# Two query tiles issued in turn in the values' matmuls of a cross-attention block

## What was changed

The tiles of a call are taken in pairs, (0, 1) and (2, 3). Within a pair the two tiles' matmuls alternate: the same product of the same 128 rows for one tile, then for the other. What stood behind each tile (`after`: transposes) now stands behind its pair, what stood ahead of each tile (`before`: waits) ahead of its pair, and the two tiles' counts of `v_used` come one matmul apart. `group_values` and the last calls are not edited: they still hand in their hooks for q = 0 to 3.

```diff
-                for q in range(NT):
-                    if before:
-                        before(q)
+                for pair in ((0, 1), (2, 3)):
+                    for q in pair:
+                        if before:
+                            before(q)
                     for kt in range(4):
-                        ins = mm3(psum[:, PV_BANKS[dh][q], :], lambda h: pT[:, h, 4 * hb + kt, q * P:(q + 1) * P],
-                                  lambda h: half_rows((hi if h == 0 else lo)[u], kt), hb == 0 and kt == 0,
-                                  hb == 1 and kt == 3)
-                    ins.then_inc(v_used, 1)
-                    if after:
-                        after(q)
+                        for n, (a, b) in enumerate(((0, 0), (0, 1), (1, 0))):
+                            for q in pair:
+                                ins = nc.tensor.matmul(psum[:, PV_BANKS[dh][q], :],
+                                                       pT[:, a, 4 * hb + kt, q * P:(q + 1) * P],
+                                                       half_rows((hi if b == 0 else lo)[u], kt),
+                                                       start=hb == 0 and kt == 0 and n == 0,
+                                                       stop=hb == 1 and kt == 3 and n == 2, skip_group_check=True)
+                                if kt == 3 and n == 2:
+                                    ins.then_inc(v_used, 1)
+                    for q in pair:
+                        if after:
+                            after(q)
```

## What the kernel has to compute

```python
q = x @ wq.T; k_new = x @ wk.T; v_new = x @ wv.T
k = concatenate([ctx, k_new]); v = concatenate([ctx, v_new])
attn = softmax(q @ k.T / sqrt(1024))
x = x + (attn @ v) @ wo.T
...
```

## The kernel as it stood

| | before |
|---|---|
| median of 3 runs | 1248.84 us (1248.83 to 1251.44) |
| profiled execution | 1251.18 us, its span 1249.4 us |
| TensorE matmul busy | 1203.8 us (96%) |
| VectorE busy | 765.1 us (61%) |
| ScalarE busy | 499.9 us (40%) |
| mean granted TensorE clock | 0.987 |
| chain that ended last | TensorE 90%, VectorE 5%, ScalarE 2% |

### Profiler output for the unedited kernel

How to read it: one execution, slowest core, us unless ns; L and a number is a source line. 1 busy time by engine, 2 the same in 40 slices (tenths; PEclk the granted TensorE clock), 3 DMA queues, 4 the chain that set the end, 5 groups by cost and what they waited for, 6 DMA issues and landing times.

```text
span 1249.4 us, 14726 instructions
## 1 busy us (share of the span) xinstructions
PE 1203.8 (96%) x5874; PEld 1003.3 (80%) x5874; DVE 765.1 (61%) x1049; ACT 499.9 (40%) x717; POOL 85.6 (7%) x141
## 2 busy tenths in 40 slices
PE   6999999999999999999999999999999999999982
PEld 4888888878888888888888888888778888789971
DVE  5332258885765756747657567543455347788887
ACT  4321334454433532443435325402223225567761
POOL 3000000000000000000000000000010011413421
PEclk9999999999999999999999999999999999999995
DMA  5222021232142141331421421331423200100001
GB/s 206 73 98 99 1 101 60 109 135 102 35 169 101 39 164 68 102 125 45 145 92 36 166 102 68 136 116 53 173 79 113 90 35 34 34 1 18 19 1 34
DMA packets 16581, 105.45 MB, mean 84 GB/s; under 512 B 2432, under 2 KB 2560, under 8 KB 4736
## 3 DMA queue, kind: packets, MB, share of 16 engines
q1 hardware_dynamic: 16224, 104.48, 23.3%
q0 software_dynamic: 288, 0.02, 0.1%
HBM read 102.38 MB, written 2.11 MB: 84 GB/s over the span
## 4 chain that ended last, share of the span: by engine, by line
PE 90%; DVE 5%; ACT 2%; POOL 1%; issue 1%; DMA 0%; POOLq 0%; DVEq 0%; ACTq 0%
PE psum L1669 53%; PE psum L1813 23%; PE psum L2059 4%; PE psum L2043 2%; PE psum L1766 2%; PE psum L2010 1%; PE psum L2015 1%; PE psum L2020 1%; PE psum L1679 1%; PE psum L2023 1%; PE psum L1970 1%; PE psum L1704 0%; POOL slot L515 0%; ACT slot L571 0%; DVE xs L1538 0%
## 5 line engine op out<-in xcount | busy, mean ns | idle before, releaser
L1669 PE MATMUL psum<-slot,xT 128*128 128x512 f32 x1776 | 450.5, 391 | 0.9 <-issue 0.9
L1669 PEld LDWEIGHTS psum<-slot,xT 128*128 128x128 f32 x1776 | 332.6, 188 | 69.4 <-issue 1.3
L1669 PE MATMUL psum<-xT,slot 128*128 128x512 f32 x744 | 172.3, 392 | 0.6 <-POOL slot L515 0.6
L1813 PE MATMUL psum<-slot,qT 128*128 128x512 f32 x680 | 163.7, 392 | 2.3 <-DVE slot L1088 1.3
L1669 PEld LDWEIGHTS psum<-xT,slot 128*128 128x128 f32 x744 | 138.9, 188 | 30.0 <-POOL slot L515 1.0
L1813 PEld LDWEIGHTS psum<-slot,qT 128*128 128x128 f32 x680 | 126.5, 188 | 28.8 <-issue 3.3
L1813 PE MATMUL psum<-slot,qs 128*128 128x512 f32 x504 | 118.4, 390 | 0.0
L658 ACT CAST slot<-slot_raw 128x2048 fp32r<-128x2048 f32 x39 | 74.9, 1919 | 100.2 <-PE psum L1669 55.9
L1813 PEld LDWEIGHTS psum<-slot,qs 128*128 128x128 f32 x504 | 94.5, 188 | 19.6
L1669 PE MATMUL psum<-xslot,xT 128*128 128x512 f32 x240 | 93.6, 390 | 0.0
L1088 DVE TENSOR_TENSOR slot<-slot_raw,slot 128x2048 fp32r<-128x2048 f32 x39 | 89.0, 2287 | 4.8 <-ACT slot L658 3.6
(11 more groups left out here) (241 smaller groups left out, 1429.9 us busy)
## 6 DMA issues: line engine op xcount, KB each, us to landing
slot_raw<-in_keys_dram SPq DMA_DIRECT2D x25, 1024.0 KB, 4.7
slot_raw<-in_values_dram SPq DMA_DIRECT2D x17, 1024.0 KB, 4.8
xslot_raw<-in_values_dram SPq DMA_DIRECT2D x15, 1024.0 KB, 4.8
xslot_raw<-in_keys_dram SPq DMA_DIRECT2D x7, 1024.0 KB, 4.9
xres<-in_x_dram SPq DMA_DIRECT2D x8, 512.0 KB, 4.3
raw<-in_wq_dram SPq DMA_DIRECT2D x4, 1024.0 KB, 6.5
raw<-in_wk_dram SPq DMA_DIRECT2D x4, 1024.0 KB, 4.8
raw<-in_wv_dram SPq DMA_DIRECT2D x4, 1024.0 KB, 4.8
```

The source lines that it names most:

```text
L1669: ins = nc.tensor.matmul(dst, st(a), mov(c), start=first and n == 0, stop=last and n == 2, skip_group_check=shared)
L1813: ins = nc.tensor.matmul(psum[:, bank0 + m, :], q_part(f, a, c, m), half_rows(k_buf(g, (K_LO if b else K_HI)[f]), c), start=first and b == ...
```

## Timing with the edit

About level: a run takes 0.36% more time than it did.

| | before | after |
|---|---|---|
| median, taken side by side | 1251.44 us, 7 runs (1248.76 to 1252.2) | 1256.08 us, 7 runs (1253.71 to 1256.83) |
| ratio | 1 | 1.0036, 95% interval 1.0026 to 1.0047 |
| span of the profiled execution | 1249.4 us | 1254.6 us |
| TensorE matmul busy | 1203.8 us | 1206.0 us |
| mean granted TensorE clock | 0.987 | 0.985 |

The change makes the kernel 0.36% slower, some 4.5 us. The times of both kernels fall on two levels, 2.5 to 3 us apart in these runs, and none of these executions was a disturbed one: the kernel before at 1248.8 us (three runs) and 1251.4 to 1252.2 us (four), the changed one at 1253.7 to 1254.1 us (three) and 1256.1 to 1256.8 us (four).

A forecast was written before the change was run, and what follows sets the result against it. TensorE was taken as the limit in the values' calls. Waits of 1.4 and 1.8 us and some tenth for the result's transposes summed to 3.3 us; added to 1248.8 us, this gave 1252.1 us, between 1249.8 and 1254.5 us.

The forecast's parts named there:

- a neighbour in another PSUM bank starts no sooner: In the values' calls, matmuls alternating between banks still take 0.227 us each, so nothing was counted for the change's 1536 matmuls.
- the moved transposes cost nothing inside the walk through the groups: Inside the walk, the next product's 12 matmuls cover the copies, out 2.54 us after the transposes start: no loss.
- the last group's first call would start 1.4 us later: Last group, first values call: waiting for the last out_add takes 2.5 us, before 0.89 to 1.1; costs 1.4 us.
- its second call 1.8 us later: Behind the last group's first call, the wait for all low copies, hidden under tile 3 before, now shows 1.8 us.
- the transposes of the result add some tenth: At the end, the transposes of the result were to add some tenth of a us.
- the sum 1248.8 + 3.3 = 1252.1 us: Whole kernel: the time before, 1248.8 us, plus 3.3 us of added cost gives the expected 1252.1 us.
- the 3.3 us: Total added cost in the last group and at the end: 1.4 us, 1.8 us and some tenth.

## Afterwards

### Why the prediction came out on the right side but short

The prediction was 1252.1 us, between 1249.8 and 1254.5 us; measured were 1256.08 us, 3.98 us more and above that range.

The main cause: at the end of the cross-attention two waits of TensorE grow by 1.35 and 1.81 us, 3.2 us of the 4.5 us that the change costs. The transposes of the softmax weights that stood behind query tiles 0 and 2 now stand behind tiles 1 and 3, so no matmuls are left behind the second lot while ScalarE and VectorE copy its blocks out of PSUM. In the traced execution TensorE's clock also fell behind the first of these waits, for 1.6 us more. The order of the matmuls themselves has no part in it that the runs can tell: with the old order of the matmuls and only the transposes moved, the kernel took 1.0037 times the time of the kernel before, where the change took 1.0036 times.

- That a neighbour in another PSUM bank starts no sooner: right. It was read from the step between two tiles before, 0.68 us for three matmuls like all others. From the first group's values to those of the last group but one, with 1152 alternating matmuls in between, it took 511.35 us against 511.36, and with alternation there alone the kernel took 1250.85 us beside 1250.79.
- That the moved transposes cost nothing inside the walk through the groups, as the next product covers the copies: right, by the same numbers.
- That the last group's first call would start 1.4 us later, on the accumulator's update that stands behind those copies, and its second call 1.8 us later, on the copies themselves: right. They measured 1.35 and 1.81 us. With the first of these calls put back into the old order the second wait was gone, and the end of the cross-attention was 1.81 us shorter than in the kernel that differs from the change only by unused matmuls in the first wait.
- That the transposes of the result add some tenth: right, 0.15 us in the wait ahead of the output weights.
- The step that failed is the last one, the sum 1248.8 + 3.3 = 1252.1 us, in both of its parts. The larger miss, 2.60 of the 3.98 us, is the time that the waits were added to. The kernel before has times near 1248.8 us and near 1251.5 us. The first three runs had the lower level in their median, 1248.84 us, by luck, as only 8 of all its 28 runs lie there; with four more the median was 1251.44 us. The trace that the sum was read from was an execution of 1251.18 us, so the sum belonged on that level: 1254.5 us, the top of the range. What sets the two levels of the kernel before was not traced, as both traced executions, its own and that of the kernel with alternation in the walk alone, fell on the upper one; it stays open.
- The other part is the 3.3 us, which left out what TensorE's clock does behind the longer wait, where the medians lie 4.64 us apart. In the profiled execution TensorE stood still for 2.5 us, and the granted clock then fell to 0.5 for 3.4 us; 24 matmuls took 7.15 us where they take 5.56 at full clock, 1.6 us more. 3.3 + 1.6 is the 4.9 us by which the stretch grew. With ten unused matmuls in the wait the clock stayed at 1.0 and the stretch grew by 3.26 us only, at about the same transfer rate; but it stayed at 1.0 also in two traces with the wait left bare.

What decides whether the clock falls stays open. The traced executions differ already at their start: that of the change had the clock at 1.00 through its first 40 us, those of the two kernels that kept the clock behind the bare wait had 0.92 in the first 20 us and 0.90 or 0.91 in the next 20, and so had the one with the filled wait. No run here tests whether the two belong together.

The Trainium skill, "TensorE: Matmul & The Clock Gate", section "Why this matters for your kernels", warns of idle gaps of TensorE between bursts of matmuls, since the clock goes back to half. The trace of the changed kernel agrees, 0.5 behind the 2.5 us wait, though the page speaks of longer gaps; in two others with the same wait the traced execution kept 1.0. In the Trainium skill, "Perfetto Trace Analysis", section "Matmuls", rotating PSUM banks between independent groups serves to let ScalarE and VectorE empty one bank while the next fills. This kernel had that already, tile by tile, and alternating matmul by matmul added nothing, 511.35 us against 511.36.

### What to carry to other kernels

When a loop over tiles is regrouped, list what hangs on its iterations (waits, transposes, counts) and ask for each what work still stands behind it: at the end of a phase the same move that is free inside it shows in full. Where the old trace already has the step that the change makes more often, here the one between two banks, its price can be read there; here it held for 1152 of them. Where a wait of TensorE grows to some microseconds, price the clock behind it as a second case with a chance of its own, and add a sum to the time of the execution that it was read from.

### What the runs showed of the hardware

A matmul of 512 columns with its own weight load started every 0.227 us at full clock (0.68 us for three), whether its neighbour added into the same bank or another. After 2.5 us without a matmul the clock was at 0.5 in one traced execution, from about 0.4 us behind the restart on and for some 3.4 us, and stayed at 1.0 in the two others traced with that wait. Behind the 1.81 and 1.89 us waits of the changed kernel it stayed at 1.0. Transfers at up to 471 GB/s did not slow matmuls that ran at full clock: 24 took 5.56 to 5.58 us beside them, and 5.54 us where none ran.
